# Token-major output, the residual on VectorE, and a deferred wait for the scatter

## The edit

The result is stored token-major: `out` takes the place of `acc`, with 256 rows more for the scatter's unused slots, and the output phase is dropped; the host takes the first 4096 rows and turns them. The host also gives x a second time, token-major, and the projection loads that. The residual is added by VectorE as it reads the projection's product, in place of TensorE's products with the identity and of ScalarE's copy, and the next loads are issued behind that addition. In the expert loop GpSimd waits for a scatter only before the next scatter, behind the next gather. The weights' split goes in 4 pieces for each of W1 and W2, and VectorE takes the first piece of W2 before the tile's output.

```diff
 # projection, SyncE
-                sp.dma_start(x_blk[:, u], x_blocks[:, :, bass.ds(b * TB, TB)]).then_inc(blk_loaded[u], DMA)
+                sp.dma_start(x_blk[:, u], x_blocks[:, bass.ds(b, 1)].rearrange("p b s c -> p (b s) c")
+                             ).then_inc(blk_loaded[u], DMA)
...
-                    sp.wait_ge(sum_ready, 2 * i + u + 1)
+                    sp.wait_ge(res_copied, START + 2 * i + u + 1)
                     load(2 * i + 2 + u, u)
                     store(i, u)
...
 # projection, TensorE
                     for c in range(CC):
-                        nc.tensor.matmul(ps_x[:, u, s], a_blk[:, u, c, tok], w_proj[:, c], start=c == 0, stop=False)
-                    for c in range(CC):
-                        mm = nc.tensor.matmul(ps_x[:, u, s, c * P:(c + 1) * P], x_blk[:, u, c, tok], ident[:],
-                                              start=False, stop=c == CC - 1)
+                        mm = nc.tensor.matmul(ps_x[:, u, s], a_blk[:, u, c, tok], w_proj[:, c],
+                                              start=c == 0, stop=c == CC - 1)
...
 # projection, ScalarE
-                act.wait_ge(sum_ready, b + 1)
-                act.wait_ge(res_stored[u], START + DMA * i)
-                act.wait_ge(tok_ready, START + b - 1)
-                nc.scalar.activation(x_res[:, u], ps_x[:, u], ACT.Copy).then_inc(res_copied, 1)
...
 # projection, VectorE
+                dve.wait_ge(blk_loaded[u], 2 * DMA * (i + 1))
+                dve.wait_ge(sum_ready, b + 1)
+                dve.wait_ge(res_stored[u], START + DMA * i)
+                nc.vector.tensor_tensor(x_res[:, u], ps_x[:, u], x_blk[:, u], ALU.add).then_inc(res_copied, 1)
                 dve.wait_ge(res_copied, START + b + 1)
...
 # expert loop, GpSimd
-            def scatter(t):
+            def scatter(t, first=False):
+                if not first:
+                    pool.wait_ge(scattered, DMA * CH * t)
+                pool.sem_inc(y_free, 1)
                 nc.gpsimd.tensor_copy(s_cols[:], scatter_idx[:, bass.ds(t * CH, CH)]).then_inc(s_copied, 1)
...
-                pool.wait_ge(scattered, DMA * CH * (t + 1))
-                pool.sem_inc(y_free, 1)
...
-            with pool.Fori(0, n_tiles) as t:
+            pool.wait_ge(xt_ready, START + 1)
+            gather(AHEAD, g_copied, START + 1)
+            scatter(0, first=True)
+            with pool.Fori(1, n_tiles) as t:
                 pool.wait_ge(xt_ready, START + t + 1)
                 gather(t + AHEAD, g_copied, START + t + 1)
                 scatter(t)
+            pool.wait_ge(scattered, DMA * CH * n_tiles)
...
 # expert loop, ScalarE (W2 likewise in pieces of JP)
-                nc.scalar.activation(w1[u][:, HIGH], w1_raw[:], ACT.Copy).then_inc(w1_high, 1)
+                for c in range(CC):
+                    for h0 in range(0, HID, HP):
+                        nc.scalar.activation(w1[u][:, HIGH, c, h0:h0 + HP], w1_raw[:, c, h0:h0 + HP], ACT.Copy
+                                             ).then_inc(w1_high, 1)
...
 # expert loop, VectorE
                 if split_next:
                     split_w1(e + 1, 1 - u)
+                    split_w2(e + 1, 1 - u, range(1))
...
-                dve.wait_ge(y_free, START + t)
+                dve.wait_ge(y_free, START + t + 1)
...
                 if split_next:
-                    split_w2(e + 1, 1 - u)
+                    split_w2(e + 1, 1 - u, range(1, PIECES))
...
-            output_phase(nc, acc_dram, ident, out)
```

More of the change, by code:

```diff
@@ L735, in _, with project_phase @@
             norm(NSB - 1)
-def project_phase(nc, x, w_proj_t, Wg, bg, attn_dram, acc_dram, tok_dram, ident, logits, first_weights,
+def project_phase(nc, x_tok_dram, w_proj_t, Wg, bg, attn_dram, acc_dram, tok_dram, ident, logits, first_weights,
                   biases):
     TS = TB // P
-    x_blocks = x.rearrange("(c p) t -> p c t", p=P)
+    x_blocks = x_tok_dram.rearrange("(b s p) c -> p b s c", p=P, s=TS)
     attn_blocks = attn_dram.rearrange("(c p) t -> p c t", p=P)
@@ L757, in project_phase @@
         dump_zero = sb("dump_zero", [P, CH, C], F32)
-        x_blk = sb("x_blk3", [P, 2, CC, TB], F32)
+        x_blk = sb("x_blk3", [P, 2, TS, C], F32)
         a_blk = sb("a_blk", [P, 2, CC, TB], F32)
@@ L899, in _ @@
         def _(act):
-            act.sem_inc(res_copied, START)
             act.sem_inc(chan_copied, START)
@@ L935, in _ @@
         def _(dve):
-            for counted in (stats_ready, rstd_ready, tok_ready, logits_ready):
+            for counted in (res_copied, stats_ready, rstd_ready, tok_ready, logits_ready):
                 dve.sem_inc(counted, START)
@@ L1207, in expert_phase @@
     U32 = mybir.dt.uint32
+    PIECES = 4
+    HP = HID // (PIECES // CC)
+    JP = HJ // PIECES
     HIGH, LOW = 0, 1
@@ L1282, in _ @@
             with sp.Fori(1, E) as e:
-                sp.wait_ge(w1_low, e)
+                sp.wait_ge(w1_low, PIECES * e)
                 sp.dma_start(w1_raw[:], W1[bass.ds(e, 1)].rearrange("e (c p) h -> (e p) c h", p=P)
                              ).then_inc(w1_loaded, DMA)
-                sp.wait_ge(w2_low, e)
+                sp.wait_ge(w2_low, PIECES * e)
                 sp.dma_start(w2_raw[:], W2[bass.ds(e, 1)].rearrange("e (j p) o -> (e p) j o", p=P)
@@ L1343, in tile @@
             def tile(t, e, u, split_next):
-                pe.wait_ge(w1_low, e + 1)
-                pe.wait_ge(w2_low, e + 1)
+                pe.wait_ge(w1_low, PIECES * (e + 1))
+                pe.wait_ge(w2_low, PIECES * (e + 1))
                 pe.wait_ge(xt_low, START + t + 1)
@@ L1377, in split @@
                 act.wait_ge(w1_loaded, DMA * (e + 1))
-                nc.scalar.activation(w1[u][:, HIGH], w1_raw[:], ACT.Copy).then_inc(w1_high, 1)
+                for c in range(CC):
+                    for h0 in range(0, HID, HP):
+                        nc.scalar.activation(w1[u][:, HIGH, c, h0:h0 + HP], w1_raw[:, c, h0:h0 + HP], ACT.Copy
+                                             ).then_inc(w1_high, 1)
                 act.wait_ge(w2_loaded, DMA * (e + 1))
-                nc.scalar.activation(w2[u][:, HIGH], w2_raw[:], ACT.Copy).then_inc(w2_high, 1)
+                for j0 in range(0, HJ, JP):
+                    nc.scalar.activation(w2[u][:, HIGH, j0:j0 + JP], w2_raw[:, j0:j0 + JP], ACT.Copy
+                                         ).then_inc(w2_high, 1)
             def turned(t):
@@ L1409, in _ @@
             act.sem_inc(gelu_done, START)
-            act.sem_inc(w1_high, 1)
-            act.sem_inc(w2_high, 1)
+            act.sem_inc(w1_high, PIECES)
+            act.sem_inc(w2_high, PIECES)
             turned(0)
@@ L1417, in split_w1, with split_w2 @@
             def split_w1(e, u):
[L1418 to L1425, removed]
+                for piece in range(PIECES):
+                    c, h0 = piece * HP // HID, piece * HP % HID
+                    dve.wait_ge(w1_high, PIECES * e + piece + 1)
+                    nc.vector.tensor_tensor(w1[u][:, LOW, c, h0:h0 + HP], w1_raw[:, c, h0:h0 + HP],
+                                            w1[u][:, HIGH, c, h0:h0 + HP].bitcast(F32), ALU.subtract
+                                            ).then_inc(w1_low, 1)
+            def split_w2(e, u, pieces):
+                for piece in pieces:
+                    j0 = piece * JP
+                    dve.wait_ge(w2_high, PIECES * e + piece + 1)
+                    nc.vector.tensor_tensor(w2[u][:, LOW, j0:j0 + JP], w2_raw[:, j0:j0 + JP],
+                                            w2[u][:, HIGH, j0:j0 + JP].bitcast(F32), ALU.subtract
+                                            ).then_inc(w2_low, 1)
             def turned(t):
@@ L1453, in tile @@
                 if split_next:
-                    split_w2(e + 1, 1 - u)
+                    split_w2(e + 1, 1 - u, range(1, PIECES))
             for counted in (xt_low, h_low, bias_added, y_weighted):
                 dve.sem_inc(counted, START)
-            dve.sem_inc(w1_low, 1)
-            dve.sem_inc(w2_low, 1)
+            dve.sem_inc(w1_low, PIECES)
+            dve.sem_inc(w2_low, PIECES)
             turned(0)
             over_experts(dve, start, tile)
[L1464 to L1505, removed]
@@ L1508, in program @@
-def program(nc, x, w_qkv_t, w_proj_t, temperature, Wg, bg, W1, b1, W2, b2, out, phases=9):
+def program(nc, x, x_rows, w_qkv_t, w_proj_t, temperature, Wg, bg, W1, b1, W2, b2, out, phases=9):
     I32 = mybir.dt.int32
@@ L1513, in program @@
     attn_dram = nc.dram_tensor("attn", [C, HW], F32, kind="Internal").ap()
-    acc_dram = nc.dram_tensor("acc", [HW + MT, C], F32, kind="Internal").ap()
     tok_dram = nc.dram_tensor("tok", [HW, C], F32, kind="Internal").ap()
@@ L1552, in program @@
                   (b2.rearrange("(a e) c -> a e c", a=1).to_broadcast([P, E, C]), b2_all)]
-        project_phase(nc, x, w_proj_t, Wg, bg, attn_dram, acc_dram, tok_dram, ident, logits, first_weights, biases)
```

(9 more changed lines are left out.)

## The program it belongs to

```python
x = x + _L0_conv_ref(_ln_c(x), w_qkv, w_proj, temperature)   # attention: 8 heads of 32 channels
t = _to_tokens(x)                                            # 4096 x 256
t = t + _L0_ffn_ref(_ln_t(t), Wg, bg, W1, b1, W2, b2)
x = _from_tokens(t, x)
...
# _L0_ffn_ref: 8 experts of 256 -> 1024 -> 256, the best 2 for each token
gate_logits = xf @ Wg + bg
top_w, top_i = jax.lax.top_k(gate_logits, TOP_K)
top_w = jax.nn.softmax(top_w, axis=-1)
w_dense = jnp.sum(jax.nn.one_hot(top_i, E, dtype=xf.dtype) * top_w[..., None], axis=1)
for e in range(E):
    h = jax.nn.gelu(xf @ W1[e] + b1[e], approximate=False)
    out = out + w_dense[:, e:e + 1] * (h @ W2[e] + b2[e])
```

## The kernel as it stood

| what | value |
|---|---|
| median of 3 runs | 1898.41 us (1896.38 to 1900.51) |
| the profiled execution's own time | 1894.95 us |
| its span | 1893.2 us, 30908 instructions |
| TensorE busy | 1770.4 us, 94% |
| VectorE busy | 1457.4 us, 77% |
| ScalarE busy | 1354.0 us, 72% |
| GpSimd busy | 261.9 us, 14% |
| projection, about | 1268 to 1353 us |
| routing, about | 1353 to 1395 us |
| expert loop, about | 1395 to 1865 us |
| output phase, about | 1865 to 1893 us |

### One profiled run, no edit

The page is one execution under the profiler, slowest core; times in us unless marked ns, Lnnn a source line. Parts: engine busy times, 40 slices in busy tenths (PEclk is TensorE's granted clock), DMA queues, the critical chain, the costliest instruction groups (busy, mean ns, idle before and its releaser), DMA issues. The chain is left out here.

```text
span 1893.2 us, 30908 instructions
## 1 busy us (share of the span) xinstructions
PE 1770.4 (94%) x11676; PEld 1098.6 (58%) x11677; DVE 1457.4 (77%) x1183; ACT 1354.0 (72%) x1784; POOL 261.9 (14%) x245
## 2 busy tenths in 40 slices
PE   8969999999999999999999999969479999999993
PEld 6764444444444444444444444428479999999993
DVE  6858999999999999999999999954554454444443
ACT  4548888888888888888888888832265565555551
POOL 3000000000000000000000000000015555555551
PEclk9989999999999999999999999979689999999997
DMA  3662011011020020020022000029113433332236
GB/s 117 205 219 58 1 27 42 1 38 30 1 47 22 1 48 20 1 51 18 1 53 82 1 1 1 12 70 316 60 62 84 89 83 89 86 86 45 45 50 195
DMA packets 70397, 116.22 MB, mean 61 GB/s; under 512 B 11477, under 2 KB 46037, under 8 KB 68821
## 3 DMA queue, kind: packets, MB, share of 16 engines
q1 hardware_dynamic: 55212, 94.68, 16.6%
q0 software_dynamic: 14400, 19.93, 6.3%
q10 hardware_dynamic: 688, 0.27, 0.1%
HBM read 68.06 MB, written 43.65 MB: 59 GB/s over the span
## 5 line engine op out<-in xcount | busy, mean ns | idle before, releaser
L688 ACT ACTIVATE probs<-ps_s 128x1024 f32<-128x1024 f32 x1024 | 967.8, 1036 | 130.7 <-PE ps_s L593 128.3
L728 DVE TENSOR_TENSOR group_sum<-group_sum,probs 128x2048 f32<-128x2048 f32 x416 | 953.4, 2292 | 41.3 <-ACT probs L688 1.1
L593 PE MATMUL ps_s<-q_rows,k_rows 128*128 128x512 f32 x2048 | 595.4, 418 | 10.9 <-POOL ident L578 10.9
L593 PEld LDWEIGHTS ps_s<-q_rows,k_rows 128*128 128x128 f32 x2048 | 351.1, 189 | 372.8 <-ACT probs L688 303.0
L605 PE MATMUL ps_o<-probs,v_tokens 128*32 128x512 f32 x4096 | 513.3, 601 | 0.0
L1398 ACT ACTIVATE h_raw<-ps_h,b_cur 128x256 f32<-128x256 f32 x296 | 122.3, 464 | 163.2 <-PE ps_h L1354 158.4
L605 PEld LDWEIGHTS ps_o<-probs,v_tokens 128*32 128x32 f32 x4096 | 98.7, 108 | 223.2 <-issue 168.6
L1437 DVE TENSOR_TENSOR h_parts<-h_raw,h_parts 128x512 fp32r<-128x512 f32 x148 | 102.1, 692 | 127.3 <-ACT h_parts L1403 127.3
L1538 POOL MEMSET ident<- 128x128 f32 x1 | 0.2, 209 | 1126.8 <-POOLq L509 1126.8
L1311 POOL DMA_INDIRECT acc<-y,s_cols x74 | 126.4, 1708 | 53.0 <-issue 28.4
L1366 PE MATMUL ps_y<-w_first,h_parts 128*128 128x256 f32 x960 | 118.3, 284 | 0.0
(11 more groups left out here) (171 smaller groups left out, 1111.7 us busy)
## 6 DMA issues: line engine op xcount, KB each, us to landing
qk_parts<-parts SPq DMA_DIRECT2D x32, 512.0 KB, 3.4
w_raw<-W SPq DMA_DIRECT2D x16, 1024.0 KB, 5.5
k_rows<-qk_parts SPq DMA_DIRECT2D x21, 512.0 KB
x_blk<-x SPq DMA_DIRECT2D x16, 512.0 KB, 5.2
q_rows<-qk_parts SPq DMA_DIRECT2D x7, 1024.0 KB
a_blk<-attn SPq DMA_DIRECT2D x8, 512.0 KB, 4.6
acc<-x_res SPq DMA_DIRECT2D x8, 512.0 KB, 6.1
tok<-x_tok SPq DMA_DIRECT2D x8, 512.0 KB, 3.6
```

Source lines behind the costliest of these rows:

```text
L593: mm = nc.tensor.matmul(ps_s[:, unit % NS, j * TB:(j + 1) * TB], k_rows[:, h % 2, kt * P:(kt + 1) * P], q_rows[:, h % 2, q0:q0 + TB], star ...
L688: nc.scalar.activation(probs[:, m % NP, half * HQ:(half + 1) * HQ], ps_s[:, unit % NS], ACT.Exp).then_inc(exp_done, 1)
L728: nc.vector.tensor_tensor(group_sum[:, (NG * n + g) % 2], first, probs[:, m % NP], ALU.add).then_inc(add_done, 1)
```

## A guess before measuring

The prediction gave each stretch its own bound: the output tail, DMA in the projection, TensorE with its gaps in the expert loop. Savings of 28 + 8 + 12 = 48 us from 1898.4 gave 1850 us, range 1842 to 1862.

## On the chip

The kernel now needs 2.7% less time.

The changed kernel takes 1848.71 us (median of 4 runs, 1845.46 to 1849.55) against 1899.46 us of the kernel before in the same comparison: a ratio of 0.9728, 95% interval 0.9704 to 0.9751, or some 51 us less. The spans of the two profiled executions differ by less, 1893.2 against 1847.1 us, which is 46.1 us. The profiled execution of the kernel before took 1894.95 us, less than any of its four timed runs here (1896.38 to 1904.04), so the rest of the 51 us is the spread between executions.

A forecast was written before the change was run, and what follows sets the result against it.

The forecast's parts named there:

- 28 us at the end: End of the kernel: nothing follows the last scatter, so the span ends near 1865 on the old clock, 28 us less.
- 8 in the projection: Projection: dropping the identity products saves 8 us, not 18, as the DMA engines become the bound.
- 12 in the expert loop: Expert loop: GpSimd's wait for the scatter moves behind the gather, so 12 us of TensorE's waits for rows go.
- one landing behind the last scatter: End of the kernel: GpSimd's wait for a scatter to land lasts at most 4.8 us, then the span ends.
- 12 of the 14.5 us behind the first wait: Expert loop: of 22.0 us of waits for gathered rows, 14.5 remain beside the longest, 7.5 at the start; 12 go.
- The split in pieces frees nothing on the path: about 0: Expert loop: splitting weights in pieces costs a few tenths of a microsecond at each of seven expert changes, gains about 0.
- TensorE's 18: Projection: the identity products dropped from TensorE over 32 steps of 128 tokens would save up to 18 us.
- so the DMA becomes the bound: Projection: each block still moves 2 MB, about 6.5 us of DMA against TensorE's 5.7 us after the change.
- the 0.55 that I took: Projection: the two identity products take about 0.55 us of each 1.31 us TensorE step of 128 tokens.
- 5.7 us a block for TensorE: Projection: TensorE's time per block falls from 7.9 us to 5.7 us, under the DMA's about 6.5 us.
- gave VectorE room: Projection: VectorE takes the residual addition, 1.2 us a block, in place of ScalarE and has room for it.
- The strongest way to end slower: Projection starves on loads waiting for VectorE's sum; router and loop inherit the low clock, say 1905 us; slower: chance 0.02.

## Afterwards

### Why the prediction was right, and where it was not

The forecast was 1850 us, 1842 to 1862, as the sum of three gains: 28 us at the end, 8 in the projection, 12 in the expert loop. The kernel took 1848.7 us. The three terms measured 25.4, 6.2 and 14.5 us in the traces. That the sum came so close is in part luck: 2.6 and 1.8 us too much at the end and in the projection stand against 2.5 us too little in the loop, and in the projection the step that gave the term failed.

**The main cause is the output phase.** The transposition of the result at the end had nothing beside it to hide behind: after the last scatter the kernel before needed 32.85 us, the changed one 7.41 us. With the phase put back alone the kernel took 1873.2 us, 24.5 us more, which is half of the gain. The forecast let the span end one landing behind the last scatter, and so took the longest wait for a landed scatter, 4.8 us, as the whole tail; the span ends 7.4 us after the last scatter instruction, which is the 2.6 us by which 28 was too much.

**The expert loop** was forecast at 12 us, because GpSimd issued each gather only behind the previous scatter's landing, so that TensorE waited for rows. The mechanism is right and the term too small. The loop fell from 464.2 to 449.7 us. TensorE's waits for rows fell by 13.6 us (22.0 to 8.4), where the forecast counted 12 of the 14.5 us behind the first wait. The clock was not in the sum: in the kernel before it was 0.91 as a mean over each of three stretches of 20 us, with waits of 3.87, 1.89 and 2.08 us in them or just ahead, and in the changed kernel it was 1.00 in every 20 us from 1420 to 1820 us. "The split in pieces frees nothing on the path: about 0" holds only together with the moved wait: with whole splits in the changed kernel the time was 1848.0 us. With the wait in its old place, behind the scatter, the pieces are worth 8.8 us (a loop of 455.7 against 464.4 us). There a GpSimd copy and a gather instruction took 1.73 and 2.43 us beside whole splits on VectorE, and 0.34 and 0.98 us beside pieces; the weights' next load, which came sooner against the gather with whole splits, may have its part in the 3.88 us that TensorE then waited. So the pieces remove some of the waits that the moved wait removes, and the moved wait alone leaves none behind the first: a loop of 449.2 us with whole splits.

**The projection** was forecast at 8 us in place of TensorE's 18, with the step "so the DMA becomes the bound". That step failed. In the steady part the changed kernel's TensorE is busy 8.00 of 8.00 us at full clock, with a block every 6.17 us (7.90 before), while the DMA share is 0.96 to 1.03. So TensorE stayed the bound there, and the DMA engines were nearly full beside it. These are the first gate product (ps_g) of the phase and the last at the steady pace, in the kernel before:

```profile
1296.20 1.85 PE L892 MATMUL ps_g<-w_gate,x_chan 128*128 128x8 f32 x16
...
1335.70 1.85 PE L892 MATMUL ps_g<-w_gate,x_chan 128*128 128x8 f32 x16
```

and the changed kernel's timeline from the first block on:

```profile
1274.23 9.21 PE L868 MATMUL ps_x<-w_proj,a_blk 128*128 128x256 f32 x32 [12.78 <-DMA x_blk<-x_rows]
...
1286.69 1.09 PE L880 MATMUL ps_t<-ident,x_tok 128*128 128x128 f32 x8 [3.25 <-DVE x_tok L959]
...
1291.72 5.56 PE L868 MATMUL ps_x<-w_proj,a_blk 128*128 128x256 f32 x16 [3.93 <-DMA x_blk<-x_rows]
...
1297.99 1.85 PE L891 MATMUL ps_g<-w_gate,x_chan 128*128 128x8 f32 x16
...
1305.81 3.70 PE L868 MATMUL ps_x<-w_proj,a_blk 128*128 128x256 f32 x16
...
1328.82 1.85 PE L891 MATMUL ps_g<-w_gate,x_chan 128*128 128x8 f32 x16
```

TensorE's 18 us were too many to start with: 7.90 - 6.17 = 1.73 us for each of 8 blocks is 13.8 us, or 0.43 us for each step of 128 tokens in place of the 0.55 that I took. The forecast's 5.7 us a block for TensorE, which made the DMA's estimated 6.5 us the bound, was 6.17.

Of these 13.8 us only part arrives, because TensorE is not through with the first blocks sooner. The gate products show it: the first stands 1.8 us later than before (1297.99 against 1296.20), the five blocks from it to the last are shorter by 8.7 us together (30.83 against 39.50), and from the last to the first index instruction of the routing it takes 0.7 us more (18.59 against 17.90): 8.7 - 1.8 - 0.7 = 6.2. At the start TensorE multiplies two blocks without a gap, then waits 3.25 us for VectorE's first normalized block and 3.93 us for the third block's x, and multiplies that block at a low clock, 5.56 us in place of 3.70. The forecast gave VectorE room; it is busy 5.5 to 6.3 of 8 us in the steady part (3.0 to 4.1 before), and at the start it is what TensorE waits for first. With the first expert's weights loaded behind the blocks the third block did not wait for x at all, so it had waited because the weights stood ahead of it on the DMA engines; the fourth then waited 0.58 us and ran at the low clock instead, the 3.25 us wait for VectorE stayed, and the routing began 4.3 us earlier, 2.6 of them within the phase. With the projection phase of before put back the kernel took 1855.9 us, 7.1 us more.

The 6.2 us are one pair of executions. The same projection code took 78.2 to 81.2 us in five executions of kernels that have the changed one, and 85.9 and 89.4 us in two that have the old one, so the saving is 4.6 to 11.2 us by the pair that is taken. The forecast of 8 lies within that, but its reason, a bound by the DMA in every block, does not.

**The sum.** Put back one at a time, the phases cost 24.5 us (output), 7.1 us (projection) and 18.7 us (the whole expert loop, 1867.4 us), together 50.3 us against the 50.8 us between the medians. The interval of each ratio is some 4 us to either side, so the agreement to half a microsecond is luck. The traces say it better: the output phase put back alone lengthened its own stretch by 24.8 us (25.4 with everything put back) and the expert loop put back alone its own by 14.7 us (14.5), so these two don't hide each other. Inside the expert loop the two parts do: 4.6 us for the wait alone and -0.7 us for the pieces alone, against 18.7 us for both (by the length of the loop 6.0, -0.5 and 14.7 us). The strongest way to end slower, that the projection starves and the low clock is inherited by what follows, showed in the changed kernel in the third block only; the router took 42.6 us before and after.

### What to carry to other kernels

A phase at the end of a kernel that only changes the layout has nothing beside it to hide behind; here it cost its whole length, 25 us: ask first whether the producer can write the final layout. Where one queue both fetches for the future and completes the past, put the wait for the past behind the fetch; here that took 15.2 us off the loop by itself, and made an independent repair of the same waits (shorter VectorE instructions) worthless. Parts that remove the same wait don't add: taken out one at a time the two lengthened the loop by 6.0 and -0.5 us, taken out together by 14.7 us. When TensorE gets faster in a pipeline's first blocks, look at what stands ahead of their loads in the DMA engines.

### What the runs showed of the hardware

Beside a VectorE subtraction with both inputs in SBUF (128 x 2048, 2.29 us) a GpSimd copy of two columns took 1.73 us and ended 0.05 us after the subtraction, where beside pieces of 128 x 512 it took 0.34 us. The Trainium skill, "SBUF — State Buffer", section "Who interferes with whom", says that a VectorE instruction with two SBUF inputs contends with a GpSimd instruction that reads SBUF; by that rule the trace agrees for the copy. Indirect DMA instructions of GpSimd were longer beside such a subtraction too: a gather instruction 2.43 us in place of 0.98 us, and with whole splits and the moved wait all six scatter instructions that overlapped one took 2.85 us, against at most 2.08 us without. Some gathers that overlapped one took no longer than others (0.97 us). These are overlaps in time; no run kept this contention apart from the other effects of the pieces.

With the old loop, in the 20 us that hold an idle time of 3.88 us, TensorE's granted clock was 0.91 as a mean, while in the changed kernel's loop, where no wait is longer than 0.9 us once it has begun, it was 1.00. The changed kernel's third block shows the same: behind 3.25 and 3.93 us of waiting, 0.78 as the mean from 1292 to 1300 us. A short wait was followed by the low clock as well. In the projection of the kernel with the old expert loop put back TensorE was busy without a gap from 1300 to 1318 us at 1.00, waited 0.56 us, and then took 5.40 us for a block, in place of 3.70; the granted clock was 0.50 from 1320 to 1322 us:

```profile
1316.00:1324.00 8.00, 7.44 (x38) 6.38 (x36) 4.17 (x15) 1.32 (x2) 0.00 (x0) 0.79 1.06 357
```

In the expert loop of the same run waits of 1.02 and 1.24 us, ending at 1432 and 1445 us, left the mean of their 20 us at 1.00.

One thing stays open. The tiles of the expert loop come in two lengths though nothing waits in either. The chain of work of the changed kernel shows the longer one, 5.66 + 0.44 + 5.66 = 11.76 us:

```profile
1804.13 0.44 PE ps_xt L1342 x4
1804.57 5.66 PE ps_y L1372 x48
1810.22 5.66 PE ps_h L1360 x48
```

and its timeline at 1429 us the shorter one, 1440.38 - 1429.04 = 11.34 us:

```profile
1429.04 0.60 PE L1342 MATMUL ps_xt<-ident,x_slots 128*128 128x128 f32 x4
1429.39 5.71 PE L1372 MATMUL ps_y<-w_first,h_parts 128*128 128x256 f32 x48
1434.94 5.61 PE L1360 MATMUL ps_h<-xt_parts,w_first 128*128 128x256 f32 x48
1440.38 0.60 PE L1342 MATMUL ps_xt<-ident,x_slots 128*128 128x128 f32 x4
```

The granted clock reads 1.00 in both, and no run here tells why. From 1400 us on 26 of the changed kernel's 36 tiles are of the longer kind (11.7 to 11.9 us without the waits), but only 9 of 37 in the kernel before, so a part of what the shorter waits gave back was taken by it. With the first expert's weights loaded later it was 31 of 36, and 5 tiles more at 0.4 us are about the 1.8 us by which that loop was longer.
